# Feed-forward pass: the short chunk fourth, down products behind it, and h transposed three chunks later

## The diff under test

The chunk of 256 columns moves from the last place to the fourth. The down products of block m-1 go from behind chunk 2 to behind chunk 3 of block m, which is now the short one, and stand ahead of that chunk's transposes instead of behind them. hq of chunk g-3 in place of g-2 is transposed behind the products of chunk g, and ScalarE copies it a chunk later as well. VectorE keeps its order within a turn; its additions of the down products move from turn 2 to turn 3 of a block. Buffers are as many as before.

```diff
-ISLS = [(0, 512), (512, 1024), (1024, 1536), (1536, 2048), (2048, 2560),
-        (2560, 2816)]
+ISLS = [(0, 512), (512, 1024), (1024, 1536), (1536, 1792), (1792, 2304),
+        (2304, 2816)]
...
             def ffn_tensor(tensor):
-                for g in range(NM * NI + 3):
+                for g in range(NM * NI + 4):
...
-                    e = g - 2
-                    if 0 <= e < NM * NI:
-
-                        i0, i1 = ISLS[e % NI]
-                        tensor.wait_ge(qh.ds, e + 1)
-                        if e >= 2:
-                            tensor.wait_ge(h_ev, e - 1)
-                        for j in range((i1 - i0) // 128):
-                            i = tensor.transpose(p_h[e % 2][:, j * 128:(j + 1) * 128],
-                                                 hq[e % 3][:, j * 128:(j + 1) * 128], identb[:])
-                        i.then_inc(h_mm)
-                    if c == 2 and m >= 1:
+                    if c == 3 and m >= 1:
                         tensor.wait_ge(h_ev, NI * m)
...
                             i.then_inc(dn_mm)
+                    e = g - 3
+                    if 0 <= e < NM * NI:
+
+                        i0, i1 = ISLS[e % NI]
+                        tensor.wait_ge(qh.ds, e + 1)
+                        if e >= 2:
+                            tensor.wait_ge(h_ev, e - 1)
+                        for j in range((i1 - i0) // 128):
+                            i = tensor.transpose(p_h[e % 2][:, j * 128:(j + 1) * 128],
+                                                 hq[e % 3][:, j * 128:(j + 1) * 128], identb[:])
+                        i.then_inc(h_mm)
...
             def ffn_scalar(scalar):
-                for g in range(NM * NI + 2):
+                for g in range(NM * NI + 3):
...
-                    e = g - 2
+                    e = g - 3
...
             def ffn_vector(vector):
-                for g in range(NM * NI + 3):
+                for g in range(NM * NI + 4):
...
-                    if g % NI == 2 and m >= 1:
+                    if g % NI == 3 and m >= 1:
```

## The program it belongs to

```python
def fp4_linear(x, w):
    xq = fp4_quant_dequant(x)      # blocks of 16 along the last axis: scale = max|x|/6, nearest of
    wq = fp4_quant_dequant(w)      # 0, .5, 1, 1.5, 2, 3, 4, 6 with sign, times the scale
    return jnp.einsum('bsk,nk->bsn', xq, wq)
gate = fp4_linear(x, w_gate)
y = fp4_linear(x, w_up)
h = jax.nn.silu(gate) * y
return fp4_linear(h, w_down)
...
x = x + mamba(xn) + ffn(xn)        # xn = layernorm(x)
```

## The kernel as it stood

| | before |
|---|---|
| time, median of 3 runs | 5013.68 us (5011.35 to 5015.25) |
| time of the profiled execution | 5010.43 us |
| its span on the slowest core (core 4) | 5008.9 us |
| spans of the eight cores | 4989.0 to 5008.9 us |
| granted TensorE clock, mean of the span, per core | 0.974 to 0.978 |
| busy in the span: PE, DVE, ACT | 4362.3, 3378.9, 2263.6 us |

### Profiler output for the unedited kernel

One profiled execution on the slowest core, in us unless ns is written; L12 is line 12 of the kernel. 1 busy time (PEld: TensorE's weight loads), 2 busy tenths in 40 slices (PEclk: granted clock), 3 DMA queues, 4 the chain that ended last, 5 costly groups with the idle time before them and its releaser, 6 DMA issues. The chain is left out here.

```text
span 5008.9 us, 94895 instructions; the slowest of 8 cores (4989.0 to 5008.9 us)
## 1 busy us (share of the span) xinstructions
PE 4362.3 (87%) x27504; PEld 2221.6 (44%) x27504; DVE 3378.9 (67%) x8181; ACT 2263.6 (45%) x3639; POOL 300.8 (6%) x654
## 2 busy tenths in 40 slices
PE   2369899989898899889899859999999999999998
PEld 1234444444444444444444424444444444444444
DVE  3567787778777777778776636666666666666665
ACT  5466666666666666666664412222222222222221
POOL 0001111111111111101111000000000000000000
PEclk9989999999999999999999989999999999999999
DMA  5312222222222222212222151111111111111110
GB/s 141 117 62 92 61 86 87 93 73 80 80 91 84 67 78 90 87 55 92 82 89 66 46 181 43 43 43 39 37 42 43 43 43 43 43 43 43 40 38 32
DMA packets 165574, 342.62 MB, mean 68 GB/s; under 512 B 26560, under 2 KB 76992, under 8 KB 163792
## 3 DMA queue, kind: packets, MB, share of 16 engines
q1 hardware_dynamic: 135760, 255.25, 16.2%
q0 software_dynamic: 23072, 75.52, 4.5%
q10 hardware_dynamic: 6240, 5.77, 0.4%
HBM read 230.95 MB, written 103.42 MB: 67 GB/s over the span
## 5 line engine op out<-in xcount | busy, mean ns | idle before, releaser
L869 PE MATMUL mm<-xhT,wnt 128*128 128x512 bf16 (+1 forms) x4352 | 1050.4, 387 | 0.0
L1746 PE MATMUL p_g<-wgt,xq 128*128 128x512 bf16 (+1 forms) x3072 | 674.2, 362 | 51.3 <-DMA xq<-s_xnq 41.5
L1797 ACT ACTIVATE gs<-p_g 128x512 f32<-128x512 f32 (+1 forms) x384 | 215.5, 561 | 1026.0 <-PE p_g L1746 1025.9
L1754 PE MATMUL p_u<-wut,xq 128*128 128x512 bf16 (+1 forms) x3072 | 671.7, 361 | 0.0
L1779 PE MATMUL p_d<-wdt,hqT 128*128 128x512 bf16 x2816 | 620.2, 380 | 0.7 <-ACT hqT L1806 0.7
L869 PEld LDWEIGHTS mm<-xhT,wnt 128*128 128x128 bf16 (+1 forms) x4352 | 413.3, 100 | 451.4 <-issue 38.3
L1818 DVE TENSOR_TENSOR hb<-p_u,gs 128x512 f32<-128x512 f32 (+1 forms) x384 | 247.6, 645 | 447.2 <-PE p_u L1754 392.8
L1806 ACT COPY hqT<-p_h 128x512 bf16<-128x512 bf16 (+1 forms) x384 | 211.1, 550 | 596.0 <-PE p_h L1767 596.0
L836 PE MATMUL mm<-wot,gbuf 128*128 128x512 bf16 x2048 | 460.6, 379 | 0.0
L1754 PEld LDWEIGHTS p_u<-wut,xq 128*128 128x128 bf16 x3072 | 300.7, 98 | 309.0 <-issue 1.9
L1746 PEld LDWEIGHTS p_g<-wgt,xq 128*128 128x128 bf16 x3072 | 285.1, 98 | 304.1 <-issue 57.9
(11 more groups left out here) (172 smaller groups left out, 6062.5 us busy)
## 6 DMA issues: line engine op xcount, KB each, us to landing
ub<-u SPq DMA_DIRECT2D x64, 512.0 KB, 4.5
dg<-s_dg SPq DMA_DIRECT2D x128, 256.0 KB, 2.7
res<-u SPq DMA_DIRECT2D x128, 256.0 KB, 3.3
s_part<-res POOLq DMA_DIRECT2D x128, 256.0 KB, 3.1
ptb<-s_part SPq DMA_DIRECT2D x64, 512.0 KB, 3.2
out<-ptb SPq DMA_DIRECT2D x64, 512.0 KB, 2.9
wld<-in_proj_w SPq DMA_DIRECT2D x33, 512.0 KB, 3.5
s_xnq<-xnqs POOLq DMA_DIRECT2D x64, 256.0 KB, 3.3
```

What stands on the lines that cost most here:

```text
L869: i = tensor.matmul(ps[0:rows, :], wnt_k[:, k, ft * 128: ft * 128 + rows], xhT[T % 2][:, k * TILE:(k + 1) * TILE], start=(k == 0), stop=(k ...
L1746: i = tensor.matmul(p_g[g % 2][:, 0:i1 - i0], x[:, k * 128:(k + 1) * 128], wgt[:, k * FFI + i0: k * FFI + i1], start=(k == 0), stop=(k == ...
L1754: i = tensor.matmul(p_u[g % 2][:, 0:i1 - i0], x[:, k * 128:(k + 1) * 128], wut[:, k * FFI + i0: k * FFI + i1], start=(k == 0), stop=(k == ...
L1797: scalar.activation(gs[g % 3][:, 0:i1 - i0], p_g[g % 2][:, 0:i1 - i0], AF.Silu).then_inc(gs_ok)
```

## Timing with the edit

Change in run time: -3.1%.

| | before | after |
|---|---|---|
| time, median of 4 runs each | 5012.52 us (5011.11 to 5015.25) | 4864.34 us (4863.10 to 4867.23) |
| ratio after / before, 95% interval | | 0.969 (0.9643 to 0.9738) |
| profiled execution: time, span of its slowest core | 5010.43, 5008.9 us | 4867.23, 4865.7 us |
| granted clock per core, mean of the span | 0.974 to 0.978 | 0.972 to 0.976 |

The kernel is faster by 148.2 us, 3.0%.

What follows compares the result with a forecast made beforehand. TensorE was taken to bound the feed-forward pass. From 5013.7 us, 141 us of waits for hq came off and 1.5 us of drain was added, giving 4874; extra loss in some blocks made it 4872 us, range 4858 to 4892.

Steps and rivals of the forecast that it cites:

- The bound and the wait: Feed-forward pass: TensorE is the limit, busy 473 of 500 us; its loss is nearly all waiting for hq, 105.9 us.
- No new wait: Down products: the short chunk's 1.76 us of products cover ScalarE's 0.6 us hqT copy; VectorE catches up during the down products.
- The way to the other side: Feed-forward pass: TensorE without pauses granted clock 0.92 over 2060 us, gain gone, about 5025 us; slower was given 0.03.
- the loss per block: Transposes waiting for hq behind three chunks: 1.70, 0.20 and 0.31 us, together 2.21 in each of 64 row blocks, 141 us.
- some blocks lose 0.2 us more: Extra loss in some row blocks of the feed-forward pass, taking the forecast from 4874 to 4872 us.
- The drain: End of the program: the last two chunks are long, which lengthens the drain by 1 to 2 us.
- The start: Start of the feed-forward pass: unchanged by the change.

## Review

### Why the prediction was right, and the term that was mis-sized

**The bound and the wait.** It was said that TensorE sets the pace of the feed-forward pass and that its one large loss is the wait for hq, the quantized h, ahead of the transposes. That held. The wait fell from 105.9 to 5.2 us, and over 62 blocks TensorE went from 1877.86 us busy of 1988.61 to 1843.78 of 1843.78.

**The main cause of the 148.2 us.** TensorE no longer waits for hq, because hq is now due one chunk later. In the kernel before, hq of a chunk was due behind the products of the chunk two places later, while VectorE finishes it only at the end of its turn for the next chunk. In the trace before that turn, ahead of the late transposes at 4955.89 us, was

```profile
4952.35 0.69 DVE L1818 TENSOR_TENSOR hb<-p_u,gs 128x512 f32<-128x512 f32 x1 [0.39 <-PE p_u L1754]
...
4955.01 0.63 DVE L158 TENSOR_TENSOR hq<-qh_code,qh_scl 128x512 bf16<-128x512 f16 x1
```

It takes 3.3 us, begins about 0.3 us after TensorE's up products are through, and TensorE starts on its result 0.25 us after its end: nearly 3.9 us in all. From the end of one chunk's up products to the end of the next chunk's, a long chunk with four transposes gives 3.67 us, 0.2 too little, and with the two of the short chunk 3.56, 0.3 too little. The short chunk gives 1.97, and with the 0.2 by which the transposes ahead of it were already late 2.17, 1.7 too little. The change makes the deadline one chunk later and the wait is gone, 2.34 us in each block.

The runs with single parts show the share of each. The later deadline with the down products moved, and the chunks in their old order, took 4862.35 us, all of the gain. With the later deadline alone the kernel took 4917.31 us: the wait for hq was gone, but the down products waited in all 64 blocks for ScalarE's copy of the transposed h, 45.9 us by the profile and 0.87 us a block from start to start. With the order of the chunks alone it took 4903.84 us: VectorE makes what is due behind the short chunk during the down products, so the 1.7 us went, and 0.53 us a block behind long chunks stayed. With the order and the moved down products, but the old deadline, it took 4904.20 us. So two things each take the large wait, the order or the depth; only the depth takes the small ones; with the old order the depth needs the down products moved; and the order is not needed in the change as a whole. Two combinations were not run: the moved down products alone, and the depth with the new order and the down products in their old place.

**No new wait.** It was said that the short chunk's products cover ScalarE's copy of the transposed h (hqT), which the down products need, that VectorE catches up during the down products, and that no other wait appears. The trace bears it out: the copy ends 0.91 us ahead of the down products, and between 3100 and 4600 us TensorE waits for nothing.

**The clock.** The way to the other side was a TensorE that, without pauses, is granted less. It did not come: in the 62 blocks the granted clock is 1.00, the 2.4 GHz level, before and after, at 94% and at 100% busy. The price put on it, about 5025 us, was a little low: the 1919 us left of the pass (2060 less 141), at a clock of 0.92, would have taken 167 us more than the 4872 named, 5039 us.

**The sizes, and the step that failed.** The time, 4864.34 us, is 7.7 us under the 4872 named and inside the range of 4858 to 4892; 148.2 us were gained where 141.7 were forecast. The mechanism was right. The step that failed is the loss per block: it was read off the three waits of one block as 0.20, 1.70 and 0.31 us and put at 2.21, 141 us in 64 blocks. Over the 62 whole blocks of the trace before it is 2.34, which in 64 blocks is 8 us more; of these the forecast allowed for 2 ("some blocks lose 0.2 us more"). About half of the 0.13 us is the size of the three waits, 0.22, 1.71 and 0.34 on the mean. The other half, 0.06, is a cost that the sum put at nothing without a reason: the gate products behind the transposes that wait longest came late as well, by 0.15 us or more in 18 of the 62 blocks. In this block of the kernel before they start 0.41 us after the transposes, which without a wait take 0.22:

```profile
3832.71 0.38 PE L1767 MATMUL p_h<-identb,hq 128*128 128x128 bf16 x4 [1.55 <-DVE hq L158]
3833.09 1.42 PEld L1746 LDWEIGHTS p_g<-wgt,xq 128*128 128x128 bf16 x8 [0.17 <-issue]
3833.12 1.89 PE L1746 MATMUL p_g<-wgt,xq 128*128 128x512 bf16 x8
```

In each of those 18 blocks, and in none of the other 44, a packet of the DMA queue that the profile names "q8 instruction" starts 0.4 to 1.1 us behind the start of these gate products. It is the only packet of any queue between 3833.0 and 3834.5 us (queue, packets, MB, share):

```profile
q8 instruction: 1, 0.02, 3.9%
```

So the second cost looks like TensorE's instructions being loaded, which shows only behind the wait; no run tried it. It went with the wait: in the changed kernel no gate products behind transposes come late in the 62 blocks.

The drain was forecast 1 to 2 us longer, because the last two chunks are now long. That held, as far as two executions can tell. The last block's first gate products stand, before and after, at

```profile
4956.19 1.89 PE L1746 MATMUL p_g<-wgt,xq 128*128 128x512 bf16 x8
```

```profile
4813.28 1.89 PE L1746 MATMUL p_g<-wgt,xq 128*128 128x512 bf16 x8
```

From there to the end of the span it is 52.7 us before and 52.4 after. That is only 0.3 less, though this block too lost its 2.2 us of waits, so the rest of it grew by about 1.9. The start was said to be unchanged; from the first gate products to those of the second block it took 36.01 us before and 32.65 after. About 2 of these 3.4 us are the first block's own wait for hq; the rest lies where weights are still being loaded, and its cause is open.

**What the busy share hid.** Of the 144.83 us that the 62 blocks gave back, the profile before booked 110.75 as idle time of TensorE (1988.61 less 1877.86). The other 34 lay in the modelled ends of the matmuls, which cover gaps of up to about 0.17 us; distances from start to start showed them. The Trainium skill, "Perfetto Trace Analysis", section "Tensor Engine Instruction (MATMUL, LD_WEIGHTS)", says that the profiler estimates the end of a TensorE instruction from its size and a delay of SBUF, in place of observing when the array has drained; this trace agrees, with 1.89 us booked for eight products that follow each other after 1.73.

### What to carry to other kernels

In a software pipeline with a fixed order on each engine, set the consumer's turn against the latency of the producer's turn for each stage in the ragged order it really comes in: a short tile shortens the deadline of whatever is due behind it, and one more stage of depth, which here needed no more buffers, can take the whole wait. Look at the next consumer too: the deeper stage brought its last copy right ahead of the down products, which need all of it, and that cost 0.87 us a block until other products stood between them. Measure waits on TensorE from start to start, since its booked idle time leaves the small ones out.

### What the runs showed of the hardware that was not expected

VectorE pauses inside a few of its turns with nothing to wait for that the profile shows. In the run with the order of the chunks alone such a pause of 0.29 us stands in the turn from 3821.21 to 3824.78 and makes it 3.57 us, where the turn two before it, without a pause, took 3.30. With the old depth TensorE then waits for it (the transposes start 2.21 us after the up products, where at this place 1.93 is usual); in the changed kernel a pause of the same length costs nothing.

The traces point to the loading of VectorE's instructions. In that run's second pass, from the first down products on, VectorE has 17 pauses of 0.16 to 0.37 us inside its turns. Counted in VectorE's own instructions, waits for semaphores included, every one of them stands a multiple of 128 behind the first, give or take two. Behind 16 of them, 0.5 to 1.0 us later, starts a packet of a queue that the profile names as one for instructions; behind times taken at random that would be so in 4% of cases. The only packet of any queue between 3820 and 3826 us (queue, packets, MB, share) is such a one:

```profile
q14 instruction: 1, 0.01, 0.5%
```

No run changed the loading, so this is a coincidence in time, though a close one, and not shown as the cause.

The Trainium skill, "Perfetto Trace Analysis", section "Optimization Strategy", says that a gap which repeats on the busiest engine can mean that SBUF or PSUM lacks room for the next tile. Here such a gap, 2.34 us in each block, went with as many buffers as before: it was a matter of the order of the work.
